# Turning three of ten probability blocks by DMA instead of TensorE in an attention and mixture-of-experts kernel

## Chip, cores and metric

The kernel runs on one core of a Trainium2 chip. The metric is the device time of one execution in microseconds; the number quoted for a kernel is the median of its timed runs. The engines are TensorE (PE, with its weight loads as PEld), VectorE (DVE), ScalarE (ACT), GpSimd (POOL) and SyncE (SP), which issues most of the DMAs.

## What is computed

Eight samples of 512 tokens and 256 features pass through one block with adaptive layer norms (LN1, LN2), causal attention with 16 heads on 4 key heads, and a mixture of 15 experts plus a shared one, of which each token takes two. Everything is wanted at fp32 accuracy.

```python
h = _layernorm(x) * (1 + ca) + sa
x = x + ga * attention(h)        # RoPE, causal softmax(q k^T / sqrt(128)) v, output projection
h = _layernorm(x) * (1 + cb) + sb
x = x + gb * (routed experts(h) + shared expert(h))
```

## The kernel before

Every engine has its own instruction stream, written by hand, with waits on semaphores between them. A product of fp32 accuracy is made of three f16 products (`split_product`, L1264 to L1268): each operand is kept as a high and a low half, ScalarE casts the high half, VectorE subtracts it to get the low half. In the loops a sample is `b` (0 to 7) and a head is `h` (0 to 15); `H` counts heads over all samples.

A sample has two stages. In **`project_phase(b)`** chunk n (0 to 19: 4 of keys, 16 of queries) is projected by TensorE, multiplied by cosine and sine on VectorE (`rot_products`, L914), turned by two SyncE DMAs that swap partition halves (`swap_halves`, L416 and L417), summed by GpSimd (`rope_sum`, L549) and split into halves (ScalarE L682, VectorE L919). Between the chunks lie the four value chunks (`V_AT`), whose low halves VectorE makes in `values_lo` (L924) and so frees their PSUM bank; the scores of heads 0, 1 and 2 (`S_AT` at n = 11, 14, 17); LN1 of the next sample on VectorE (`modulate_first`, `modulate_first_rest`, at n = 7 to 11); and the output projection of the sample before. Chunks 0 to 3 of sample b + 1 are done in the last rounds of sample b's attention.

**`attention(b)`** has one round for each head. In round h, TensorE makes the scores of head h + 3 (`AHEAD = 3`), turns the ten 128 by 128 blocks of the lower triangle of head h + 1's probabilities with transposes into PSUM (`transpose_p`, L1370), and multiplies head h's turned probabilities by the values (`attend`). VectorE takes the maxima of the scores (L932), the low halves of the turned probabilities (L943), the low half of head h's result (`head_lo`, L948) and, when all four exponentials of head h + 3 are there, the reciprocals of their sums (`inverse`, L937). ScalarE takes the high halves of the turned blocks (`transposed_p`, L703, one evacuation of 512, one of 512 and one of 256 columns), three of the four exponentials of head h + 3 (L696, `STRIPS[:3]`), head h's high half (`head_hi`, L708), and the fourth exponential (256 columns). GpSimd waits for the reciprocals and scales head h + 3's probabilities in place (`normalise`, L559): four instructions of 512, 128, 384 and 256 columns. In rounds 13 to 15 no head is left to score. For samples 1 to 7, GpSimd also does LN2's small steps in round 0 (`inverse_std`, `mean_shift`) and its scaling and shift in rounds 2 and 3 (`modulate`, L539, L543).

TensorE's order in round h makes a ring with ScalarE: the last score strip (256 columns) goes into the bank that ScalarE's fourth exponential of the head before must have read (`E_DONE`), the transposes stand behind it, and ScalarE's next round begins with the first turned group. Probabilities lie in `pr` with four slots (`h % GRP`).

At the start, SyncE loads x of sample 0 (L387), the weights, and, when the weights are split, all of the other seven samples' x in one DMA of 3,584 KB (L408); the swaps of chunks 0 to 3 stand behind it in the same queue. After the eight samples come the weights of the experts and the expert tiles, which the change doesn't touch.

Of the kernel before, what the change touches and what calls it, by code (L numbers as in the profile page):

```python
# [7 lines left out]
def adaln_moe_kernel(nc, x, c_t, wmod, wqkv_t, wo_t, gate_t, w13_t, w2_t, rope, tabc, tokc, out):  # L8
# [48 lines left out]
    RSLOTS = 4  # L57
    STAGES = 4
# [8 lines left out]
    PT_AT = [0, 512, 1024, 896]  # L67

    ctx = ExitStack()
    with ctx:  # L70
# [115 lines left out]
        wst = [pr[:, :, :].rearrange("p a b -> p (a b)")[:, 6 * D:6 * D + NPROJ],  # L186
# [3 lines left out]
        mrow = pr[0:B, :, :].rearrange("p a b -> p (a b)")[:, 0:6 * D]  # L190
# [13 lines left out]
        x0_loaded, x_loaded = sem("x0_loaded"), sem("x_loaded")  # L204
# [28 lines left out]
        exp_done = sem("exp_done")  # L233
        probs_transposed, probs_t_hi = sem("probs_transposed"), sem("probs_t_hi")
# [39 lines left out]
        PTB = 3  # L274
# [19 lines left out]
        PT_BANK = [(3, 0), (4, 0), (5, 0), (4, 384)]  # L294
        PT_EVAC = [(3, 0, 512), (4, 512, 512), (5, 1024, 256)]
# [16 lines left out]
        S_AT = {11: 0, 14: 1, 17: 2}  # L312
        ROT_AT = {1: 16, 2: 17, 3: 18, 7: 19}
# [68 lines left out]
        def _(sp):  # L382
# [25 lines left out]
            sp.dma_start(xs[:, TT:, :], xd[:, TT:, :]).then_inc(x_loaded, 16)  # L408
# [9 lines left out]

            sp.wait_ge(ln1_done, TT)
# [3 lines left out]
            for b in range(B):  # L423
                for n in range(NKV, NQK):
                    swap_halves(b, n)
                if b > 0:
                    sp.wait_ge(ln2_done, b * TT)
                    mod_rows(rb, b, 2, 3, rows_b_loaded)
                    sp.dma_start(hsh[:, (b - 1) * TT:b * TT, :], hm_b[:, :, 0:D]).then_inc(shared_rows_stored, 16)
                if b + 1 < B:  # L430
                    sp.wait_ge(ln1_done, (b + 2) * TT)
                    if b + 2 < B:
                        mod_rows(ra, b + 2, 0, 2, rows_a_loaded)
                    for n in range(NKV):
                        swap_halves(b + 1, n)
# [55 lines left out]
        def _(pool):  # L491
# [87 lines left out]
            def project_phase(b):  # L579
# [3 lines left out]
                for n in range(NKV - 1 if b > 0 else 0, NQK):  # L583
# [76 lines left out]
        def _(act):  # L660
# [63 lines left out]
            def project_phase(b):  # L724

                for n in range(NQK - 2):
# [3 lines left out]
                    if n + 2 in S_AT:  # L730
                        exps(b, S_AT[n + 2])
                transposed_p(b, 0)

            def attention(b):

                for h in range(NH):
# [14 lines left out]
                    if h < 2:  # L751
                        rot_hi(b, NQK - 2 + h)
# [47 lines left out]
        def _(dve):  # L800
# [786 lines left out]
```

## Time and profile before

| | us |
|---|---|
| median of 3 runs | 1499.46 (1497.42 to 1500.32) |
| the profiled execution, time | 1504.14 |
| its span, first to last instruction | 1502.5 |
| PE busy | 1316.5 (88%) |
| DVE busy | 1272.4 (85%) |
| POOL busy | 863.3 (57%) |
| ACT busy | 791.1 (53%) |

Busy time is the union of an engine's instructions. Matmuls are pipelined and their ends modelled, so two that follow each other with a short gap still look busy without a break; the gap is seen in the start times and in the waits of the weight loads (PEld). "Mean ns" is the length of one instruction, of which the last part can overlap the next one. A row's bracket gives the idle time of the engine ahead of it and who ended it.

### The profile page before, as it was taken

What the parts mean: (1) busy time and instruction counts of PE and PEld (TensorE: products, weight loads), DVE (VectorE), ACT (ScalarE), POOL (GpSimd) and SP (SyncE); (2) the same over time, 40 slices, a digit from 0 to 9 for tenths busy, and PEclk for the clock granted to TensorE, in tenths of its full rate; (3) what the DMA queues carried; (4) which work ended last, traced back from release to release, by engine and by line L of the source; (5) the groups of instructions that cost most, each with busy time, mean ns of one, the idle gap of its engine ahead of it and who ended that gap; (6) DMA issues with size and microseconds to landing.
All of it is one profiled execution on the core that took longest, in us unless ns stands there. A gap on an engine that the chain in (4) does not pass through costs nothing. (4 is left out here: it accounts for less than half of the span.)

```text
span 1502.5 us, 29471 instructions
## 1 busy us (share of the span) xinstructions
PE 1316.5 (88%) x9791; PEld 904.4 (60%) x9791; DVE 1272.4 (85%) x2908; ACT 791.1 (53%) x2207; POOL 863.3 (57%) x1072
## 2 busy tenths in 40 slices
PE   3579999999999999999999999999999339999960
PEld 0146666666666666566656665666667328888850
DVE  5698888898889988988988898888886668999968
ACT  3147637843783477358536843883587124444420
POOL 0365457656856684677478656856775050255555
PEclk7799999999999999999999999999999769999985
DMA  6530031123003310421131123104223262344437
GB/s 235 170 82 1 17 85 42 33 64 92 20 29 92 78 33 8 106 57 33 36 99 36 33 68 88 39 1 110 61 69 133 69 186 75 91 128 129 126 107 267
DMA packets 78639, 121.31 MB, mean 81 GB/s; under 512 B 11695, under 2 KB 49714, under 8 KB 77372
## 3 DMA queue, kind: packets, MB, share of 16 engines
q1 hardware_dynamic: 66588, 96.18, 23.9%
q0 software_dynamic: 7680, 19.06, 3.7%
q10 hardware_dynamic: 4224, 4.19, 0.8%
q8 instruction: 82, 1.34, 0.4%
q14 instruction: 65, 0.53, 0.1%
HBM read 49.96 MB, written 29.57 MB: 53 GB/s over the span
## 5 line engine op out<-in xcount | busy, mean ns | idle before, releaser
L559 POOL TENSOR_TENSOR pr<-pr,rinv 128x512 f32<-128x512 f32 (+3 forms) x512 | 365.4, 744 | 178.1 <-DVE rinv L937 178.1
L549 POOL TENSOR_TENSOR rot<-rot,rt 128x512 f32<-128x512 f32 x160 | 209.6, 1313 | 228.4 <-DMA rt<-rot 227.6
L696 ACT ACTIVATE pr<-ps,negm 128x512 f32<-128x512 f32 (+3 forms) x512 | 269.9, 545 | 57.9 <-DVE negm L932 57.8
L703 ACT ACTIVATE pt_hi<-ps 128x512 f16<-128x512 f32 (+1 forms) x384 | 174.8, 527 | 117.7 <-PE ps L1370 115.9
L914 DVE TENSOR_TENSOR rot<-ps,ropes 128x1024 f32<-128x1024 f32 x160 | 194.8, 1223 | 46.9 <-PE ps L1268 39.7
L682 ACT CAST qk_hi<-rot 128x512 f16<-128x512 f32 x160 | 99.2, 620 | 237.4 <-POOL rot L549 237.3
L943 DVE SCALAR_TENSOR_TENSOR pt_lo<-ps,pt_hi 128x512 f16<-128x512 f32 (+1 forms) x384 | 215.5, 594 | 10.2 <-ACT pt_hi L703 7.3
L932 DVE TENSOR_REDUCE negm<-ps 128x1 f32<-128x512 f32 (+3 forms) x512 | 222.6, 480 | 0.0
L1370 PE MATMUL ps<-ident,pr 128*128 128x128 f32 x1280 | 165.7, 277 | 20.3 <-POOL pr L559 14.3
L1266 PE MATMUL ps<-qk_hi 128*128 128x512 f16 (+3 forms) x512 | 155.0, 303 | 6.3 <-ACT pr L696 5.2
L1370 PEld LDWEIGHTS ps<-ident,pr 128*128 128x128 f32 x1280 | 141.8, 143 | 29.7 <-POOL pr L559 16.0
L919 DVE TENSOR_TENSOR qk_lo<-rot,qk_hi 128x512 f16<-128x512 f32 x160 | 145.7, 910 | 12.5 <-ACT qk_hi L682 12.5
L1266 PE MATMUL ps<-pt_hi,v_hi 128*128 128x512 f16 (+3 forms) x512 | 154.2, 301 | 0.1
L1267 PE MATMUL ps<-pt_lo,v_hi 128*128 128x512 f16 (+3 forms) x512 | 154.0, 301 | 0.0
L1268 PE MATMUL ps<-qk_hi,qk_lo 128*128 128x512 f16 (+3 forms) x512 | 153.2, 299 | 0.0
L1267 PE MATMUL ps<-qk_lo,qk_hi 128*128 128x512 f16 (+3 forms) x512 | 153.2, 299 | 0.0
L948 DVE SCALAR_TENSOR_TENSOR qk_lo<-ps,qk_hi 128x512 f16<-128x512 f32 x128 | 88.5, 692 | 73.8 <-ACT qk_hi L708 73.8
L1268 PE MATMUL ps<-pt_hi,v_lo 128*128 128x512 f16 (+3 forms) x512 | 146.9, 300 | 0.0
L1266 PE MATMUL ps<-wo_hi,qk_hi 128*128 128x256 f16 x512 | 140.4, 274 | 0.0
L1267 PE MATMUL ps<-wo_lo,qk_hi 128*128 128x256 f16 x512 | 140.4, 274 | 0.0
L1268 PE MATMUL ps<-wo_hi,qk_lo 128*128 128x256 f16 x512 | 140.4, 274 | 0.0
L1266 PE MATMUL ps<-hT_hi,wqkv_hi 128*128 128x512 f16 x320 | 123.2, 385 | 19.0 <-DVE rot L914 17.5
(197 smaller groups left out, 3053.0 us busy)
## 6 DMA issues: line engine op xcount, KB each, us to landing
rt<-rot SPq DMA_DIRECT2D x320, 128.0 KB, 2.3
xt<-expert_in SPq DMA_DIRECT2D x80, 130.0 KB, 2.1
yk<-results SPq DMA_DIRECT2D x16, 512.0 KB, 6.8
stage<-w_t SPq DMA_DIRECT2D x4, 1408.0 KB
expert_in<-hm_b SPq DMA_DIRECT2D x8, 512.0 KB, 5.6
xt<-expert_in SPq DMA_DIRECT2D x32, 128.0 KB, 2.2
out<-yo ACTq DMA_DIRECT2D x8, 512.0 KB, 5.3
xs<-x SPq DMA_DIRECT2D x1, 3584.0 KB, 13.3
```

What stands on the lines that cost most here:

```text
L549: nc.gpsimd.tensor_tensor(rt1[:, r, :], rt1[:, r, :], rt2[:, r, :], ALU.subtract).then_inc(qk_rotated, 1)
L559: last = nc.gpsimd.tensor_tensor(p, p, rinv[:, slot, i:i + 1].to_broadcast([128, w]), ALU.mult)
L696: nc.scalar.activation(pr[:, slot, P_AT[i]:P_AT[i] + w], ps[:, bank, col:col + w], ACT.Exp, bias=negm[:, slot, i:i + 1], accum_out=rsum[:, ...
L703: nc.scalar.activation(pt_hi[:, h % 2, at:at + w], ps[:, bank, 0:w], ACT.Copy, scale=PSCALE).then_inc(probs_t_hi, 1)
L914: nc.vector.tensor_tensor(rot[:, r, :, :], ps[:, chunk_bank(n), :].unsqueeze(1).to_broadcast([128, 2, S]), ropes[:, :, :], ALU.mult).then_ ...
L919: nc.vector.tensor_tensor(qk_lo[:, n, :], rt1[:, n % RSLOTS, :], qk_hi[:, n, :], ALU.subtract).then_inc(qk_lo_set, 1)
L932: nc.vector.tensor_reduce(negm[:, slot, i:i + 1], ps[:, bank, col:col + 128 * (i + 1)], AX.X, ALU.max, negate=True).then_inc(max_ready, 1)
L943: nc.vector.scalar_tensor_tensor(pt_lo[:, h % 2, at:at + w], ps[:, bank, 0:w], PSCALE, pt_hi[:, h % 2, at:at + w], ALU.mult, ALU.subtract) ...
L1266: nc.tensor.matmul(dst, a_hi, b_hi, start=first, stop=False, skip_group_check=True)
L1267: nc.tensor.matmul(dst, a_hi, b_lo, start=False, stop=False, skip_group_check=True)
L1268: return nc.tensor.matmul(dst, a_lo, b_hi, start=False, stop=last, skip_group_check=True)
L1370: last = nc.tensor.transpose(ps[:, bank, col + (i - j) * 128:col + (i - j + 1) * 128], pr[:, h % GRP, at:at + 128], ident[:, :])
```

## The change

- **Blocks.** Of the ten blocks of a head, TensorE still turns the seven of key blocks 0 and 1. The other three (key blocks 2 and 3 of query strips 2 and 3) are turned by one SyncE DMA transpose of 128 x 768 f16 elements (192 KB) for each head, SBUF to SBUF. For that GpSimd scales them by 1024 times the reciprocal, ScalarE casts the high half (`blocks_hi`, 256 and 128 columns), GpSimd subtracts it for the low half (`blocks_lo`, 256 and 128 columns).
- **Evacuation.** ScalarE and VectorE evacuate 512 and 384 columns instead of 512, 512 and 256.
- **Buffers.** `pr` has 3 slots instead of 4; the halves ahead of the turn (`pw`) have 3, the turned ones (`ptd`) 2, so the DMA of head h + 2 waits until head h's `attend` is done. The last part of `attend` waits for the DMA.
- **Order.** `values_lo` goes ahead of `rot_products`. LN1's steps are spread over n = 6 to 15. GpSimd's scaling of head 2 goes ahead of `rope_sum` of chunks 18 and 19, and so do both `x_add`. The 3,584 KB load becomes 512 KB at the old place and 3,072 KB behind the last swap of sample 0, ahead of the first DMA transpose. Some SBUF regions of the setup move.

```diff
+            def turn_blocks(b, h):
+                H = b * NH + h
+                sp.wait_ge(probs_lo, H + 1)
+                if H > 1:
+                    sp.wait_ge(pv_product, H - 1)
+                sp.dma_start_transpose(ptd[:, H % 2, :, :, :].rearrange("p n c q -> p (n c) q"),
+                                       pw[:, H % PSLOTS, :, :, :].rearrange("p n c q -> p (n c q)")).then_inc(blocks_turned[H % 2], 16)
...
                 for n in range(NKV, NQK):
                     swap_halves(b, n)
+                if b == 0:
+                    sp.dma_start(xs[:, 2 * TT:, :], xd[:, 2 * TT:, :]).then_inc(x_loaded, 16)
+                for h in range(NH):
+                    turn_blocks(b, h)
+                    if h == 0 and b + 2 < B:
+                        sp.wait_ge(ln1_done, (b + 2) * TT)
+                        mod_rows(ra, b + 2, 0, 2, rows_a_loaded)
+                    if h == 5 and b > 0:
+                        sp.wait_ge(ln2_done, b * TT)
+                        mod_rows(rb, b, 2, 3, rows_b_loaded)
+                        sp.dma_start(hsh[:, (b - 1) * TT:b * TT, :], hm_b[:, :, 0:D]).then_inc(shared_rows_stored, 16)
...
+                H, slot, s = b * NH + h, h % GRP, h % PSLOTS
+                pool.wait_ge(sum_inverted, H + 1)
+                nc.gpsimd.tensor_scalar(rinvk[:, slot, :], rinv[:, slot, :], PSCALE, 1.0, ALU.mult, ALU.mult).then_inc(inverse_scaled, 1)
+                for i in STRIPS:
+                    w = min(128 * (i + 1), 256)
+                    p = pr[:, s, P_AT[i]:P_AT[i] + w]
                     last = nc.gpsimd.tensor_tensor(p, p, rinv[:, slot, i:i + 1].to_broadcast([128, w]), ALU.mult)
                 last.then_inc(probs_ready, 1)
+                pool.wait_ge(inverse_scaled, H + 1)
+                for i in (3, 2):
+                    w = 128 * (i - 1)
+                    p = pr[:, s, P_AT[i] + 256:P_AT[i] + 256 + w]
+                    last = nc.gpsimd.tensor_tensor(p, p, rinvk[:, slot, i:i + 1].to_broadcast([128, w]), ALU.mult)
+                last.then_inc(blocks_scaled, 1)
...
             def attention(b):
                 for h in range(NH):
+                    if h + 2 < NH:
+                        blocks_lo(b, h + 2)
                     if h + AHEAD < NH:
                         normalise(b, h + AHEAD)
...
+            def blocks_hi(b, h):
+                H, s = b * NH + h, h % PSLOTS
+                act.wait_ge(blocks_scaled, H + 1)
+                if H >= PSLOTS:
+                    act.wait_ge(blocks_turned[(H - PSLOTS) % 2], 16 * ((H - PSLOTS) // 2 + 1))
+                for i in (3, 2):
+                    n = i - 2
+                    p = pr[:, s, P_AT[i] + 256:P_AT[i] + 256 + 128 * (n + 1)].rearrange("p (n q) -> p n q", q=128)
+                    last = nc.scalar.copy(pw[:, H % PSLOTS, n:2 * n + 1, 0, :], p)
+                last.then_inc(probs_hi, 1)
...
                     if h + AHEAD < NH:
                         exps(b, h + AHEAD, STRIPS[:3])
+                    if h + 2 < NH:
+                        blocks_hi(b, h + 2)
                     head_hi(b, h)
                     if h + AHEAD < NH:
                         exps(b, h + AHEAD, STRIPS[3:])
...
-                for j in range(TT):
-                    pe.wait_ge(probs_t_lo, H * PTB + (1, 2, 3, 3)[j])
+                for j in range(2):
+                    pe.wait_ge(probs_t_lo, H * PTB + j + 1)
...
+                pe.wait_ge(blocks_turned[r], 16 * (H // 2 + 1))
+                for j, n in ((2, slice(0, 2)), (3, slice(2, 3))):
+                    end = split_product(ps[:, 6 + r, 128 * j:512].rearrange("p (n q) -> p n q", q=128), v_hi[:, j, vs],
+                                        v_lo[:, j, vs], ptd[:, r, n, 0, :], ptd[:, r, n, 1, :], False, j == TT - 1)
                 end.then_inc(pv_product, 1)
```

In the order of GpSimd's and ScalarE's project phase:

```diff
+LN1_FIRST, LN1_REST = {6: 0, 7: 1, 9: 2, 12: 3}, {8: 0, 10: 1, 13: 2, 15: 3}
...
                     if n == 12:
                         normalise(b, 0)
+                    if n == 14:
+                        blocks_lo(b, 0)
                     if n == 15:
                         normalise(b, 1)
-                    if b > 0 and n in (17, 18):
-                        x_add(b - 1, n - 17)
-                normalise(b, 2)
+                    if n == 17:
+                        if b > 0:
+                            x_add(b - 1, 0)
+                            x_add(b - 1, 1)
+                        normalise(b, 2)
+                        blocks_lo(b, 1)
```

## Rows read from the trace of the kernel before

**Rows 1.** Busy us in an attention stage: PE, PEld, DVE, ACT, POOL; clock, DMA.
```profile
810.00:882.00 72.00, 71.20 (x565) 48.31 (x564) 62.50 (x160) 56.00 (x168) 42.87 (x62) 0.99 0.08 22
```

**Rows 2.** The waits: engine, line, waited for; us in total, times, longest.
```profile
ACT pt_hi L703 <- PE ps L1370: 115.9, 95, 3.9
PEld ps L1266 <- ACT pr L696: 49.9, 173, 0.4
PE ps L1266 <- DVE v_lo L924: 14.9, 10, 2.5
PE ps L1370 <- POOL pr L559: 14.3, 8, 2.7
```

**Rows 3.** The timeline of round 8 of sample 4: start us, us, engine, line.
```profile
705.50 0.17 DVE L937 RECIPROCAL rinv<-rsum 128x4 f32<-128x4 f32 x1
705.75 3.11 POOL L559 TENSOR_TENSOR pr<-pr,rinv 128x512 f32<-128x512 f32 x4 [2.37 <-DVE rinv L937]
705.77 1.26 PE L1370 MATMUL ps<-ident,pr 128*128 128x128 f32 x10
706.41 1.36 ACT L703 ACTIVATE pt_hi<-ps 128x512 f16<-128x512 f32 x3
709.21 0.63 ACT L708 ACTIVATE qk_hi<-ps 128x512 f16<-128x512 f32 x1
709.87 0.69 DVE L948 SCALAR_TENSOR_TENSOR qk_lo<-ps,qk_hi 128x512 f16<-128x512 f32 x1 [0.49 <-ACT qk_hi L708]
710.48 0.17 DVE L937 RECIPROCAL rinv<-rsum 128x4 f32<-128x4 f32 x1
710.72 1.04 POOL L559 TENSOR_TENSOR pr<-pr,rinv 128x512 f32<-128x512 f32 x1 [1.86 <-DVE rinv L937]
```

**Rows 4.** Groups by line and shape, 693 to 730 us: busy us, mean ns.
```profile
L559 POOL TENSOR_TENSOR pr<-pr,rinv 128x256 f32<-128x256 f32 x8 | 4.9, 612 | 0.0
L559 POOL TENSOR_TENSOR pr<-pr,rinv 128x128 f32<-128x128 f32 x7 | 2.8, 398 | 0.0
```

**Rows 5.** The timeline of POOL, SP and DVE where sample 4's attention begins.
```profile
658.94 1.74 POOL L530 TENSOR_TENSOR xs<-xs,xn 128x512 f32<-128x512 f32 x1
661.38 0.60 SPq L417 DMA_DIRECT2D rt<-rot  x1
662.52 1.27 POOL L549 TENSOR_TENSOR rot<-rot,rt 128x512 f32<-128x512 f32 x1 [1.85 <-DMA rt<-rot]
671.62 0.20 POOL L515 TENSOR_TENSOR vare<-mv,cst 128x4 f32<-128x4 f32 x1
673.22 0.20 POOL L524 TENSOR_TENSOR shift<-nmean,rstd 128x4 f32<-128x4 f32 x1
673.77 0.17 DVE L937 RECIPROCAL rinv<-rsum 128x4 f32<-128x4 f32 x1
695.34 0.17 DVE L937 RECIPROCAL rinv<-rsum 128x4 f32<-128x4 f32 x1
```

**Rows 6.** POOL's timeline in round 2 of sample 6: LN2's first half.
```profile
961.82 0.19 POOL L379 TENSOR_TENSOR carry<-ident 128x1 f32<-128x1 f32 x1
965.15 2.75 POOL L559 TENSOR_TENSOR pr<-pr,rinv 128x512 f32<-128x512 f32 x4
```

**Rows 7.** DMA issues by tile: KB each, median us from issue to landing.
```profile
rt<-rot SPq DMA_DIRECT2D x320, 128.0 KB, 2.3
yk<-results SPq DMA_DIRECT2D x16, 512.0 KB, 6.8
xs<-x SPq DMA_DIRECT2D x1, 3584.0 KB, 13.3
```

**Rows 8.** The timeline of sample 0: first low half, last swap, third part of `attend`.
```profile
56.57 1.08 DVE L919 TENSOR_TENSOR qk_lo<-rot,qk_hi 128x512 f16<-128x512 f32 x1 [12.54 <-ACT qk_hi L682]
105.81 0.59 SPq L417 DMA_DIRECT2D rt<-rot  x1
112.01 0.27 PE L1266 MATMUL ps<-pt_hi,v_hi 128*128 128x256 f16 x1
```

More of the change, by code:

```diff
@@ L57, in adaln_moe_kernel @@
     RSLOTS = 4
+    PSLOTS = 3
     STAGES = 4
@@ L66, in adaln_moe_kernel @@
     P_AT = [0, 128, 384, 768]
-    PT_AT = [0, 512, 1024, 896]
+    PT_AT = [0, 512]
+    PTW = 896
     ctx = ExitStack()
@@ L97, in adaln_moe_kernel @@
         v_lo = sb("v_lo", [128, TT, NKV * HD], f16, p1)
-        pr = sb("pr", [128, GRP, PW], fp32, p1)
-        pt_hi = sb("pt_hi", [128, 2, PW], f16, p1)
-        pt_lo = sb("pt_lo", [128, 2, PW], f16, p1)
+        pr = sb("pr", [128, PSLOTS, PW], fp32, p1)
+        pt_hi = sb("pt_hi", [128, 2, PTW], f16, p1)
+        pt_lo = sb("pt_lo", [128, 2, PTW], f16, p1)
+        pw = sb("pw", [128, PSLOTS, 3, 2, 128], f16, p1)
+        ptd = sb("ptd", [128, 2, 3, 2, 128], f16, p1)
+        rinvk = sb("rinvk", [128, GRP, TT], fp32, p1)
         qk_hi = sb("qk_hi", [128, NQK, S], f16, p1)
@@ L233, in adaln_moe_kernel @@
         exp_done = sem("exp_done")
+        inverse_scaled = sem("inverse_scaled")
+        blocks_scaled = sem("blocks_scaled")
+        probs_hi, probs_lo = sem("probs_hi"), sem("probs_lo")
+        blocks_turned = [sem("blocks_turned0"), sem("blocks_turned1")]
         probs_transposed, probs_t_hi = sem("probs_transposed"), sem("probs_t_hi")
@@ L731, in project_phase @@
                         exps(b, S_AT[n + 2])
+                    if n in (13, 16):
+                        blocks_hi(b, (n - 13) // 3)
                 transposed_p(b, 0)
@@ L965, in project_phase @@
                         rot_lo(b, n - RSLOTS)
+                    if n - 1 in V_AT:
+                        values_lo(b, V_AT[n - 1])
                     if n == 18 and b > 0:
@@ L1361, in transpose_p @@
                     pe.wait_ge(out_gated, b)
-                for j in (0, 1, 3, 2):
-                    bank, col = PT_BANK[j]
-                    if h > 0 and j != 3:
+                for j, (bank, at, w) in enumerate(PT_EVAC):
+                    if h > 0:
                         pe.wait_ge(probs_t_lo, (H - 1) * PTB + (j + 1))
-                    if h == 0 and j == 2:
-                        pe.wait_ge(rope_products, b * NQK + NQK - 2)
                     for i in range(j, TT):
                         at = P_AT[i] + 128 * j
-                        last = nc.tensor.transpose(ps[:, bank, col + (i - j) * 128:col + (i - j + 1) * 128],
-                                                   pr[:, h % GRP, at:at + 128], ident[:, :])
-                    if j != 1:
-                        last.then_inc(probs_transposed, 1)
+                        last = nc.tensor.transpose(ps[:, bank, (i - j) * 128:(i - j + 1) * 128],
+                                                   pr[:, h % PSLOTS, at:at + 128], ident[:, :])
+                    last.then_inc(probs_transposed, 1)
             def attend(b, h):
```

61 lines of the change are left out of this document (28 added, 33 removed).

## The prediction

> **What bounds the kernel now.** I read the busy time by stage, then the waits, then one round instruction by instruction. In an attention stage TensorE looks busy for 71.20 of 72 us [rows 1]. The ends of matmuls are modelled, so I ask the waits too: its weight loads wait for ScalarE's exponentials 173 times, 49.9 us in all, and ScalarE waits for the turned blocks 95 times, 115.9 us, about one wait a round [rows 2]. That is a ring. In a plain round, from one reciprocal to the next, 705.50 to 710.48, it takes 4.98 us [rows 3]: ScalarE works without a break from 706.41 on (turned blocks, three exponentials, the head's high half, the fourth exponential), then TensorE's last score strip and first transposes must pass before ScalarE goes on. GpSimd is no part of the ring: its four scalings take 2.75 to 3.11 us, then it idles about 1.9 us for the next reciprocal, and its result is wanted a round later [rows 3]. Outside the attention TensorE has two waits that the change aims at: 14.9 us for value low halves and 14.3 us for scaled probabilities [rows 2]. At the start VectorE stands 12.5 us because the first swaps lie behind the 3,584 KB load [rows 7, 8].
>
> **What comes off.** *Transposes.* Ten take 1.26 us with a last one of 0.27, so one costs 0.11 [rows 3]; three fewer are 0.33 us a head. In rounds with scores the ring, not TensorE's sum, sets the pace, so I count them only where TensorE leads: rounds 13 to 15 and the last transposes of the project phase, 4 x 0.33 = 1.3 us a sample, 10.6 in all. *VectorE's third evacuation* stood ahead of a wait of 0.49 us for `head_hi` [rows 3]: it lengthens that wait and gives nothing. *Values.* Of the 14.9 us I take 10 (bounds 0 and 14.9): VectorE has LN1 steps moved out of these rounds, but has them back at n = 12 to 15. *Third head.* The 14.3 us go as such; what is late next is worked out below. *Load of x.* VectorE's stall shrinks from 12.5 us to about 2 (the swap's 2.3, one sum of 1.3, one cast, against what lies ahead): 10.4 off [rows 5, 7, 8].
>
> **A new ring through GpSimd.** `blocks_hi(h+2)` stands in ScalarE's stream ahead of `head_hi(h)` and the fourth exponential, so the reciprocals of head h + 3 now wait for GpSimd's last scaling of head h + 2, and GpSimd's next scaling waits for those reciprocals. Its length:
> - GpSimd: four instructions of 256 columns and two of 128, 4 x 0.61 + 2 x 0.40 [rows 4], less 0.04 of overlap at each of five joints, is 3.04; the small scaling of the reciprocals, priced by small steps of 0.19 to 0.20 with overlap [rows 5, 6], 0.15. Together 3.2, where there were 2.75.
> - ScalarE: the two casts. Three evacuations of 1,280 columns take 1.36 [rows 3], so 384 columns are 0.41 if SBUF reads cost as PSUM reads do (up to 0.7). A hop of 0.06.
> - From the start of `head_hi` (709.21) to GpSimd's next start (710.72): 1.51, over `head_lo` and the reciprocal [rows 3].
>
> 3.2 + 0.06 + 0.41 + 1.51 = 5.18 against 4.98: 0.2 more in each plain round (bounds 0 and 0.6). The old ring stays as it was: ScalarE loses 384 columns of evacuation and gets 384 of casts. `blocks_lo` (0.61 + 0.40, overlapped 0.97; f16 operands may change that) fits into the 1.51. Where VectorE's SBUF work falls on a scaling (3.11 against 2.75, rounds 1, 2, 3 and 7) 0.36 is added [rows 3, 6]. The rounds with LN1's or LN2's evacuations have room on this ring.
>
> **The start of each attention** (sample 4, old clock, the upstream gain apart). GpSimd: two `x_add` from 658.94 to 662.0, head 2 to 665.2, `blocks_lo(1)` 666.2, two rope sums 668.7, `blocks_lo(2)` 669.7, head 3 to 672.9. So head 4's reciprocals come 0.06 + 0.41 + 1.27 = 1.75 later at 674.6, before at 673.77 [rows 5]. The wait that was removed is back as this one. Then LN2's four small steps, 1.8 (671.62 to 673.42), to 674.7, `blocks_lo(3)`, head 4 with 0.36 to 679.2, reciprocals of 5 at 681.0, head 5 to 684.8, LN2's first half 3.33 (961.82 to 965.15 [rows 6]) to 688.1, `blocks_lo(5)`, head 6 to 692.3, LN2's second half 3.1 to 695.4, `blocks_lo(6)`, head 7 to 699.6, reciprocals of head 8 at 701.4. Before: 695.34 [rows 5]. **6.1 us lost.** Before, LN2's steps lay in GpSimd's idle time; now `blocks_lo` and the next scaling queue behind them, and ScalarE, VectorE and TensorE behind these. Four more plain rounds, one with 0.36: 1.0.
>
> **The DMA.** `turn_blocks(0)` can start when the last swap is issued (662.0) and is wanted from about 663.6; 192 KB lies between a swap (128 KB, 2.3 us) and 512 KB (6.8 us) [rows 5, 7]. I take 4, nearer to the first. Head 0 is then done at 666.6 and head 3's reciprocals are there at 668.4; GpSimd isn't free for them before 669.7, so up to about 5 us cost nothing. Later heads have two rounds. A rule bears on this. The Trainium skill ("Advanced Engine Details and Errata", X-Bar Transpose (TRN2)) says that transposing DMAs run as fast as plain ones; by it the 4 us would be near 3, and the sum the same. For GpSimd, "GPSIMD Engine Reference", Engine selection, calls two-input elementwise work about twice as slow there as on VectorE, which speaks against giving it this work; the sum above uses the trace's lengths.
>
> In sample 0 the last swap is issued at 105.8; 10.4 earlier is 95.4 [rows 8]. Now 3,072 KB, 11.4 us by the 13.3 of 3,584 KB, stand ahead of the first turn [rows 7]. It lands near 109, `attend(0)` ends near 109.6, the third part began at 112.01 before. Carried through GpSimd to head 4's reciprocals: 2.8 earlier, not 10.4. Its plain rounds cost 2.0 + 1.1.
>
> **Sum.** Samples 1 to 7: 6.1 + 1.0 - 1.3 = 5.8, times 7 = 40.6. Values: -10. Sample 0: -2.8 + 3.1 - 1.3 = -1.0. Together +29.6 on a span of 1502.5; that execution took 1504.14, the median of the runs shown is 1499.46. 1499.46 + 29 = **1528 us**.
>
> **Rivals.**
> *The new ring doesn't bind* (the side of faster). If GpSimd's six scalings or the casts are shorter than the sum by over 0.2, and LN2's steps find room, the 14.9, 14.3, 10.6 and 2.8 count: up to 42 off, 1458; with half of it about 1480. For it: 5.18 against 4.98 is close. Against: between the reciprocals of heads 4 and 8 there were 21.6 us (673.77 to 695.34 [rows 5]), and four scalings, four `blocks_lo` and LN2's halves are 12.8 + 3.9 + 6.4 = 23.1 us of GpSimd, ring or no ring. 0.20.
> *The costs and gains cancel*: ring at 4.98, LN2 costing 3 a sample, all of the gains: 1499, same. 0.07.
> *The DMA is late*: 8 us instead of 4 adds 2.7 to each sample at `attend(0)`: 1549. It decides from 5.3 us on. 0.12.
> *The DMA queue is the bound*: from 5.2 us of queue time a head each excess is paid by 16 heads. At the 512 KB row's 6.8: (13 x 1.6 + 3 x 3.1) x 8 = 240, some 1768. Against: the same queue moves 128 KB swaps two at a time. 0.05. "VectorE: DVE Perf Modes" of the Trainium skill, The three transpose paths, gives 1309 ns for one 128 x 128 block by DMA. Six in a row would be an estimated 7.9 us a head, about 1880; no row here shows it.
> *The forecast*: 0.56, with its own range 1510 to 1548.
>
> **How the numbers follow.** A difference under 0.2% (3 us) can't be told from none. Faster 0.20, same 0.08, slower 0.72. The range 1484 to 1552 takes in half of the faster rival and the late DMA, and leaves out about 2 in 10.
>
> **What would show it.** The reciprocals (L937) 5.2 us apart in plain rounds and 7 to 8 in rounds 3 to 5; ScalarE waiting for GpSimd ahead of the `blocks_hi` casts; GpSimd's waits for reciprocals much smaller than the 1.86 us of a plain round [rows 3]; TensorE's waits for values near zero; the DMA transpose near 4 us. Wrong if ScalarE's casts start at once after its third exponential, or if TensorE waits for the turned blocks in many rounds.

## Result, and the profile after

The changed kernel takes 1567.09 us (1564.97 to 1568.96), the one before in the same session 1499.89: ratio 1.0448 [1.0426, 1.0469], so 67 us slower. I had predicted 28 us slower, 1528 in a range of 1484 to 1552. The direction held, the size didn't: the terms are compared one by one below. The page of the kernel after, with its busy times and DMA packets (before: span 1502.5 us, 78,639 packets, 11,695 of them under 512 B; POOL 863.3 us):

```profile
span 1567.3 us, 29952 instructions
PE 1282.5 (82%) x9407; PEld 867.6 (55%) x9407; DVE 1211.1 (77%) x2780; ACT 815.1 (52%) x2335; POOL 1066.9 (68%) x1712
DMA packets 181061, 146.51 MB, mean 93 GB/s; under 512 B 114111, under 2 KB 152130, under 8 KB 179788
```

GpSimd has 204 us more to do, TensorE 34 less. The waits after, to be read beside [rows 2]:

```profile
DVE qk_lo L1012 <- ACT qk_hi L768: 228.1, 127, 9.2
...
PEld ps L1330 <- ACT pr L744: 134.1, 166, 2.7
...
PE ps L1330 <- ACT pr L744: 94.7, 104, 2.4
...
ACT pw L757 <- POOL pr L587: 66.6, 61, 2.9
POOL pw L597 <- ACT pw L757: 64.3, 83, 2.4
...
POOL rinvk L577 <- DVE rinv L1001: 28.1, 76, 7.5
...
PE ps L1330 <- DMA ptd<-pw: 18.4, 10, 6.7
...
PE ps L1330 <- DVE run L1150: 8.6, 7, 2.1
...
PE ps L1349 <- POOL hm_b L565: 3.4, 7, 0.5
...
PE ps L1330 <- DVE v_lo L988: 0.9, 1, 0.9
...
PE ps L1431 <- POOL pr L581: 0.2, 1, 0.2
```

Three engines now wait for one another in a circle that starts at GpSimd's last scaling: ScalarE's casts wait for it, `head_lo` waits for ScalarE (73.8 us in all have become 228.1), the reciprocals stand behind `head_lo` in VectorE's stream, and GpSimd's next scaling waits for them. TensorE is held up beside it: the last score strip's weight loads wait for ScalarE (49.9 us have become 134.1). The two waits that the change aimed at are gone (the 14.3 us are 0.2, and of the 14.9 for values 0.9 are left).

The circle in one plain round (a round without LN1's or LN2's work), as [rows 3]:

```profile
740.16 2.11 POOL L581 TENSOR_TENSOR pr<-pr,rinv 128x256 f32<-128x256 f32 x4
...
742.23 0.97 POOL L587 TENSOR_TENSOR pr<-pr,rinvk 128x256 f32<-128x256 f32 x2
...
743.23 0.60 ACT L757 CAST pw<-pr 128x256 f16<-128x256 f32 x2 [0.48 <-POOL pr L587]
...
743.75 0.59 ACT L768 ACTIVATE qk_hi<-ps 128x512 f16<-128x512 f32 x1
...
744.36 0.69 DVE L1012 SCALAR_TENSOR_TENSOR qk_lo<-ps,qk_hi 128x512 f16<-128x512 f32 x1 [1.68 <-ACT qk_hi L768]
...
744.97 0.17 DVE L1001 RECIPROCAL rinv<-rsum 128x4 f32<-128x4 f32 x1
...
745.23 0.19 POOL L577 TENSOR_SCALAR rinvk<-rinv 128x4 f32<-128x4 f32 x1 [0.26 <-DVE rinv L1001]
```

From the four scalings to the next small one it is 5.07 us, and 0.27 lie between a small one's start and theirs: 5.34, where [rows 3] had 4.98 and I had added up 5.18. The scalings with the small one are 3.31 (I took 3.2), hop and casts 0.55 (0.47), the rest 1.48 (1.51).

The spans between reciprocals, summed from their start times in both timelines (L937 before, L1001 after), against my terms:

| us | before | after | difference | predicted |
|---|---|---|---|---|
| start to head 0 of sample 1 | 217.7 | 222.6 | +4.9 | -1.0 |
| samples 1 to 7, heads 0 to 3 | 198.6 | 206.0 | +7.4 | 0 |
| heads 3 to 8 | 202.8 | 243.7 | +40.9 | +42.7 |
| heads 8 to 15 | 254.2 | 268.0 | +13.8 | +7.0 |
| head 15 to the next head 0 (six times) | 272.7 | 267.1 | -5.6 | -17.8 |
| after the last | 356.6 | 360.0 | +3.4 | -1.3 |

Of the 64.8 us between the two spans, 61.4 lie ahead of the last reciprocal, in the eight samples, and the largest term came as worked out. GpSimd's queue in that stretch (sample 4, heads 4 to 8), from a timeline of POOL:

```profile
708.30 0.55 POOL L577 TENSOR_SCALAR rinvk<-rinv 128x4 f32<-128x4 f32 x1 [0.26 <-DVE rinv L1001]
708.92 2.11 POOL L581 TENSOR_TENSOR pr<-pr,rinv 128x256 f32<-128x256 f32 x4
...
712.07 1.41 POOL L561 TENSOR_TENSOR rt<-xn,rows_b 128x256 f32<-128x256 f32 x2
713.43 1.86 POOL L565 TENSOR_TENSOR hm_b<-rt,rows_b 128x256 f32<-128x256 f32 x2
715.25 1.05 POOL L597 TENSOR_TENSOR pw<-pr,pw 128x256 f16<-128x256 f32 x2
...
723.79 2.11 POOL L581 TENSOR_TENSOR pr<-pr,rinv 128x256 f32<-128x256 f32 x4
725.86 0.97 POOL L587 TENSOR_TENSOR pr<-pr,rinvk 128x256 f32<-128x256 f32 x2
727.55 1.05 POOL L597 TENSOR_TENSOR pw<-pr,pw 128x256 f16<-128x256 f32 x2 [0.71 <-ACT pw L757]
```

From 708.92 to 726.83 no gap of it reaches 0.1 us. The clock is not the cause. The windows view of samples 2 and 4 (heads 4 to 8), then of two stretches of 3 us in sample 4; columns as in [rows 1], the clock behind POOL's count:

```profile
406.75:433.92 27.17, 19.68 (x150) 12.85 (x149) 17.35 (x39) 20.40 (x60) 24.90 (x47) 1.00 0.28 64
701.43:728.61 27.18, 22.55 (x150) 14.49 (x149) 17.46 (x39) 20.52 (x60) 24.91 (x47) 0.87 0.28 64
719.40:722.40 3.00, 1.06 (x10) 1.03 (x11) 1.53 (x5) 1.57 (x6) 3.00 (x6) 1.00 0.00 0
722.40:725.40 3.00, 3.00 (x13) 1.66 (x12) 2.66 (x6) 2.67 (x8) 2.84 (x8) 0.50 0.61 144
```

In sample 4 TensorE, busy for 1.06 of 3 us, is granted 0.50, the 1.2 GHz level, in the next 3 us; sample 2 kept 2.4 GHz throughout. Both took 27.2 us, with 24.9 us of GpSimd.

### The profile page after: what moved, and what is told of

The parts are those of the page before. It is cut to its first block and busy times, and to the rows that moved or that the text cites. A ratio compares the mean times of both kernels' runs of the same rounds, so it can differ in the third digit from the quotient of the medians.

```text
span 1567.3 us, 29952 instructions
## 1 busy us (share of the span) xinstructions
PE 1282.5 (82%) x9407; PEld 867.6 (55%) x9407; DVE 1211.1 (77%) x2780; ACT 815.1 (52%) x2335; POOL 1066.9 (68%) x1712
## 2 busy tenths in 40 slices
DMA packets 181061, 146.51 MB, mean 93 GB/s; under 512 B 114111, under 2 KB 152130, under 8 KB 179788
## 5 line engine op out<-in xcount | busy, mean ns | idle before, releaser
L744 ACT ACTIVATE pr<-ps,negm 128x512 f32<-128x512 f32 (+3 forms) x512 | 265.2, 533 | 45.6 <-DVE negm L996 45.6
L581 POOL TENSOR_TENSOR pr<-pr,rinv 128x256 f32<-128x256 f32 (+1 forms) x512 | 273.1, 564 | 10.2
L1012 DVE SCALAR_TENSOR_TENSOR qk_lo<-ps,qk_hi 128x512 f16<-128x512 f32 x128 | 88.5, 691 | 228.1 <-ACT qk_hi L768 228.1
L597 POOL TENSOR_TENSOR pw<-pr,pw 128x256 f16<-128x256 f32 (+1 forms) x256 | 141.7, 574 | 64.3 <-ACT pw L757 64.3
L763 ACT ACTIVATE pt_hi<-ps 128x512 f16<-128x512 f32 (+1 forms) x256 | 125.4, 540 | 98.4 <-PE ps L1431 98.2
L1007 DVE SCALAR_TENSOR_TENSOR pt_lo<-ps,pt_hi 128x512 f16<-128x512 f32 (+1 forms) x256 | 146.8, 615 | 7.4 <-ACT pt_hi L763 4.9
L983 DVE TENSOR_TENSOR qk_lo<-rot,qk_hi 128x512 f16<-128x512 f32 x160 | 149.6, 935 | 3.1 <-ACT qk_hi L728 3.1
L1330 PEld LDWEIGHTS ps<-qk_hi 128*128 128x128 f16 x512 | 49.8, 97 | 157.9 <-ACT pr L744 134.1
L1431 PE MATMUL ps<-ident,pr 128*128 128x128 f32 x896 | 124.7, 281 | 13.8 <-DVE pt_lo L1007 12.8
L587 POOL TENSOR_TENSOR pr<-pr,rinvk 128x256 f32<-128x256 f32 (+1 forms) x256 | 126.3, 514 | 0.0
L1331 PE MATMUL ps<-hT_lo,wqkv_hi 128*128 128x512 f16 x320 | 122.6, 383 | 0.0
```

The source lines that it names most:

```text
L587: last = nc.gpsimd.tensor_tensor(p, p, rinvk[:, slot, i:i + 1].to_broadcast([128, w]), ALU.mult)
L597: last = nc.gpsimd.tensor_tensor(pw[:, H % PSLOTS, n:2 * n + 1, 1, :], p, pw[:, H % PSLOTS, n:2 * n + 1, 0, :], ALU.subtract)
L744: nc.scalar.activation(pr[:, h % PSLOTS, P_AT[i]:P_AT[i] + w], ps[:, bank, col:col + w], ACT.Exp, bias=negm[:, slot, i:i + 1], accum_out=r ...
L983: nc.vector.tensor_tensor(qk_lo[:, n, :], rt1[:, n % RSLOTS, :], qk_hi[:, n, :], ALU.subtract).then_inc(qk_lo_set, 1)
L1007: nc.vector.scalar_tensor_tensor(pt_lo[:, h % 2, at:at + w], ps[:, bank, 0:w], PSCALE, pt_hi[:, h % 2, at:at + w], ALU.mult, ALU.subtract) ...
L1330: nc.tensor.matmul(dst, a_hi, b_hi, start=first, stop=False, skip_group_check=True)
```

## Experiments

Each is compared with the kernel before in its own session. "Heads 4 to 8" and the like are means over samples 1 to 6 of the time between these reciprocals (heads 4 to 8: before 21.5, after 27.1), sums are over samples 1 to 7. Where a run is set against the kernel after, the difference is that of the medians; they come from different sessions, and the ratios give differences that are up to 4 us larger or smaller.

**1. The orders alone.** The kernel before, with the load split, LN1's steps, `values_lo`, head 2's scaling and `x_add` where the change puts them:

```diff
-            sp.dma_start(xs[:, TT:, :], xd[:, TT:, :]).then_inc(x_loaded, 16)
+            sp.dma_start(xs[:, TT:2 * TT, :], xd[:, TT:2 * TT, :]).then_inc(x1_loaded, 16)
...
+                if b == 0:
+                    sp.dma_start(xs[:, 2 * TT:, :], xd[:, 2 * TT:, :]).then_inc(x_loaded, 16)
```

> The kernel before with the orders alone: the load of x split into 512 KB and, behind the last swap of sample 0, 3,072 KB; LN1's steps at n = 6 to 15; values_lo ahead of rot_products; GpSimd's scaling of head 2 and both x_add ahead of rope_sum of chunks 18 and 19. No block is turned by DMA. Theory (the turned blocks cost, the orders gain): the load gives 10.4 us, as no turn stands behind the 3,072 KB; the values give up to 14.9 and most likely 10; the third head's scaling gives some of its 14.3. Together 20 to 35 us off: about 1470, the blocks part then costs about 90 us for itself. Rival (the orders cost in themselves, because LN1's steps on VectorE at n = 12 to 15 and x_add ahead of the rope sums delay the start of the attention): the time is within 5 us of before, or above it, and the blocks part costs about 65.

1468.03 us, ratio 0.9771 [0.9748, 0.9795]: 34 us faster, at the upper end of what was expected. The orders gain 34, so turning the blocks costs about 100. By stretches: up to head 0 of sample 1 -8.3, heads 0 to 3 -2.0, heads 3 to 8 -13.5 (the third head's 14.3 us of waits), head 15 to the next -12.7 (the values). TensorE's waits for the values fell from 14.9 to 0.9 us, those for scaled probabilities from 14.3 to 0.4.

**2 to 4. Which part of the turned blocks.** Three edits of the kernel after.

```diff
-                    if h + 2 < NH:
-                        blocks_hi(b, h + 2)
                     head_hi(b, h)
                     if h + AHEAD < NH:
                         exps(b, h + AHEAD, STRIPS[3:])
+                    if h + 2 < NH:
+                        blocks_hi(b, h + 2)
```

> The kernel after with one move: blocks_hi(h + 2) stands behind the fourth exponential in ScalarE's stream, not ahead of head_hi(h). The same work is done on every engine. Theory (the ring through GpSimd: scaling, casts, head_hi, head_lo, reciprocals, scaling): the casts leave the path from the scaling to the next reciprocals. GpSimd's cycle is then blocks_lo 1.05 + scaling 3.3 + the casts and hops about 0.6 = 4.95, so plain rounds fall from 5.34 to 4.95 to 5.0, and the chain of heads 4 to 8 loses nothing but these 0.4 each: 15 to 35 us less than after, about 1540. Rival 1 (GpSimd's amount of work is the cost): no change, within 5 us of 1567. Rival 2 (the turned blocks become late, as the cast starts later and the DMA with it): above 1567, and TensorE waits for the DMA in plain rounds.

1548.29 us, ratio 1.0310 [1.0286, 1.0334]: 19 us less than after. Heads 12 to 15 fell from 16.5 to 14.9, and plain rounds lie between 4.6 and 5.2 (the one between heads 10 and 11, with the scaling that takes 0.36 longer, rose to 6.4). But heads 4 to 8 stayed at 27.3, which I hadn't expected: there GpSimd's queue sets the pace, and a later cast adds a wait to it. LN2's rows now come late to TensorE, in both rounds (3.4 us in 7 waits after):

```profile
PE ps L1349 <- POOL hm_b L565: 23.1, 14, 2.0
```

```diff
-                    w = min(128 * (i + 1), 256)
+                    w = 128 * (i + 1)
...
-                for i in (3, 2):
-                    w = 128 * (i - 1)
-                    p = pr[:, s, P_AT[i] + 256:P_AT[i] + 256 + w]
-                    last = nc.gpsimd.tensor_tensor(p, p, rinvk[:, slot, i:i + 1].to_broadcast([128, w]), ALU.mult)
```

> The kernel after with GpSimd's work of before in the scaling: four instructions over the full widths, no scaling of the reciprocals by 1024 and no second group; the blocks that go by DMA lack the factor 1024, so the output is not the reference's. Casts, blocks_lo and the DMA stay. Theory (the ring through GpSimd): the ring is about 0.55 us shorter (3.31 becomes 2.75), 4.8, less than the old ring of 5.0, so plain rounds fall from 5.34 to about 5.0 and the chain of heads 4 to 8 by 4 x 0.55 = 2.2 us: 8 x (7 x 0.35 + 2.2 + 1.5) about 40 us less, some 1525. Rival (the ring is not through GpSimd's scaling but through the DMA or through ScalarE's amount of work): within 5 us of 1567.

1526.78 us, ratio 1.0167 [1.0142, 1.0192]: 40 us less than after, as expected. Plain rounds 5.1, heads 3 to 8 together 30 us less over the seven samples.

```diff
-                sp.dma_start_transpose(ptd[:, H % 2, :, :, :].rearrange("p n c q -> p (n c) q"),
+                sp.dma_start(ptd[:, H % 2, :, :, :].rearrange("p n c q -> p (n c) q"),
```

> The kernel after with a plain DMA of the same 192 KB in place of the DMA transpose: the three blocks arrive unturned, so the output is not the reference's; waits and order are as they were. Theory (the turn's own length costs nothing beyond sample 0, as it lies in two rounds' time): within 5 us of 1567, whichever of the two is shorter. Rival (the turn's 2.5 us or its many small packets slow the kernel, by lateness or by contention at SBUF or in SyncE's issue of 1.2 us): 10 us or more less than 1567, and GpSimd's and VectorE's instructions shorter.

1566.96 us, ratio 1.0427 [1.0401, 1.0454]: no change from 1.0448. Turning the blocks on the way costs nothing over copying them; what any DMA there costs, this run doesn't tell. DMA issues of after, then of the plain copy (us to landing last):

```profile
ptd<-pw SPq DMA_TRANSPOSE x128, 2.6
```

```profile
ptd<-pw SPq DMA_DIRECT2D x128, 192.0 KB, 2.1
```

**5 and 6. The low halves on VectorE.** First that alone, then with all that should free GpSimd: four full-width scalings, ScalarE's cast multiplying by 1024, casts late. Shown are the lines of the low halves and of the cast.

```diff
-                pool.wait_ge(probs_hi, H + 1)
+                dve.wait_ge(probs_hi, H + 1)
...
-                    last = nc.gpsimd.tensor_tensor(pw[:, H % PSLOTS, n:2 * n + 1, 1, :], p, pw[:, H % PSLOTS, n:2 * n + 1, 0, :],
+                    last = nc.vector.tensor_tensor(pw[:, H % PSLOTS, n:2 * n + 1, 1, :], p, pw[:, H % PSLOTS, n:2 * n + 1, 0, :],
```

> The kernel after with blocks_lo on VectorE (ahead of head_lo) instead of GpSimd; the casts stay ahead of head_hi. GpSimd loses 1.05 us a head. Theory (two different costs: a ring through GpSimd's scaling, casts, head_hi, head_lo and reciprocals in plain rounds; GpSimd's queue of work, the scalings, blocks_lo and LN2, between the reciprocals of heads 3 and 8): blocks_lo is not in the ring, as it lies beside head_hi and head_lo, so plain rounds stay at 5.3 to 5.4; between heads 3 and 8 five blocks_lo leave the queue, 3 to 5 us a sample, 20 to 35 in all: about 1538. Rival (one cost, GpSimd's busy time): plain rounds fall too, to about 5.0, and the time to 1510 or less. Rival 2 (VectorE becomes the bound, as blocks_lo stands ahead of head_lo there): plain rounds above 5.5, no gain.

1555.58 us, ratio 1.0352 [1.0333, 1.0370]: two costs, as expected. Plain rounds stayed at 5.4, heads 3 to 8 lost 28 us over the samples; but heads 0 to 3 rose by 14, as VectorE has more to do in the project phase. Net 12 us less instead of 29.

```diff
+                    last = nc.vector.scalar_tensor_tensor(pw[:, H % PSLOTS, n:2 * n + 1, 1, :], p, PSCALE,
+                                                          pw[:, H % PSLOTS, n:2 * n + 1, 0, :], ALU.mult, ALU.subtract)
...
+                    last = nc.scalar.activation(pw[:, H % PSLOTS, n:2 * n + 1, 0, :], p, ACT.Copy, scale=PSCALE)
```

> The kernel after with GpSimd's work as before: four scalings over the full widths; ScalarE's casts multiply by 1024 themselves and stand behind the fourth exponential; VectorE makes the low halves from the product with 1024, at the start of the next round, where its third evacuation was. The same is computed. Theory: no ring through GpSimd is left, and its queue is that of before; the round is the old ring's 5.0, rounds 13 to 15 gain up to 1.3 us a sample by the three transposes, and the orders' 33.7 us stay: 1458 to 1472. Rival (the turn by DMA itself, the third slot of pr or the casts in ScalarE cost): plain rounds stay above 5.1 and the time above 1490.

1529.92 us, ratio 1.0192 [1.0173, 1.0210]. Missed by about 60: no ring and no queue of GpSimd is left, yet it is far above the orders alone, at a time that the rival named (above 1490). VectorE's groups by shape, of this kernel and of the kernel before:

```profile
L987 DVE SCALAR_TENSOR_TENSOR pw<-pr,pw 128x128 f16<-128x128 f32 x128 | 90.4, 706 | 0.0
L987 DVE SCALAR_TENSOR_TENSOR pw<-pr,pw 128x256 f16<-128x256 f32 x128 | 85.2, 666 | 0.3 <-ACT pw L734 0.3
```

```profile
L943 DVE SCALAR_TENSOR_TENSOR pt_lo<-ps,pt_hi 128x256 f16<-128x256 f32 x128 | 53.2, 416 | 0.0
```

1.37 us a head from SBUF, where the third evacuation, which it replaces, took 0.42 from PSUM. 128 columns take longer than 256, so the length isn't work. One more kernel settles it.

**7. The same without these low halves** from the fourth head on.

```diff
                 H, s = b * NH + h, h % PSLOTS
+                if H >= PSLOTS:
+                    return
                 dve.wait_ge(probs_hi, H + 1)
```

> The kernel e6_all without the low halves of the DMA-turned blocks from the fourth head on: VectorE does not make them and old ones are turned, so the output is not the reference's. Casts, the 192 KB turn and all else stay. Theory (what e6_all has left over the orders alone, 62 us, is VectorE's low halves, 0.28 to 1.53 us an instruction from SBUF beside GpSimd's where an evacuation of 256 columns from PSUM took 0.41, and 8 us of the first turn behind the load): about 1478 to 1485. Rival (the casts on ScalarE, the third slot of pr or the turn itself cost the rest): above 1505.

1469.79 us, ratio 0.9814 [0.9791, 0.9836]: 60 us less than with them (57 by the ratios). The waits for these halves go with them, so the run prices both together: nearly all of what was left. Against the orders alone the profiled executions have the same span (1465.9 and 1466.9 us) and the ratios differ by 6 us, so casts, turn and three slots of `pr` cost together at most some 6 us more than the shorter rounds give back. Windows view, heads 4 to 8 and 8 to 12 of sample 4, with them and then without:

```profile
685.84:708.41 22.57, 19.79 (x148) 12.87 (x148) 21.81 (x46) 20.23 (x61) 18.74 (x25) 1.00 0.29 70
708.41:729.71 21.30, 18.90 (x164) 12.70 (x164) 20.91 (x50) 17.70 (x61) 12.06 (x16) 1.00 0.21 45
```

```profile
652.13:673.78 21.65, 19.77 (x150) 12.87 (x149) 17.00 (x39) 19.96 (x62) 17.73 (x25) 1.00 0.26 70
673.78:693.63 19.85, 18.90 (x166) 12.72 (x165) 16.36 (x43) 17.25 (x61) 11.37 (x16) 1.00 0.37 52
```

VectorE is busy for 20.91 of 21.30 us with them: it has become the bound. Without them a plain round of sample 0 takes 4.6 us, less than the 4.98 of [rows 3]. ScalarE's evacuation is 0.98 us instead of 1.36, and the casts fall into its wait for TensorE's transposes:

```profile
142.90 0.51 ACT L722 ACTIVATE pr<-ps,negm 128x256 f32<-128x256 f32 x1
...
143.35 0.65 ACT L735 ACTIVATE pw<-pr 128x256 f16<-128x256 f32 x2
144.60 0.60 ACT L741 ACTIVATE pt_hi<-ps 128x512 f16<-128x512 f32 x1 [0.59 <-PE ps L1427]
```

**8 and 9. More LN2 work for GpSimd**, in the kernel before and in the one after.

```diff
                     pool.wait_ge(shared_rows_stored, b * 16 + 16)
+                    nc.gpsimd.tensor_tensor(spare[:, :], hc[:, i, :], rows_b[:, 1, :], ALU.add).then_inc(spare_done, 1)
                     nc.gpsimd.tensor_tensor(hm_b[:, i, 0:D], hc[:, i, :], rows_b[:, 1, :], ALU.add).then_inc(ln2_done, 1)
```

> The kernel before with four more additions of 128 x 256 on GpSimd in LN2's modulate (0.72 us each, 2.9 a sample, 20 us of GpSimd's time in all; their result goes to a spare buffer). Theory (before, GpSimd has some 2.4 us to spare between the reciprocals of heads 4 and 8): 0 to 7 us more than before. Rival (LN2's work on GpSimd costs its length in either kernel): 20 us more.

> The kernel after with the same four additions in LN2's modulate. Theory (GpSimd's queue is the bound between the reciprocals of heads 3 and 8): the whole 2.9 us a sample, 20 to 24 us more than 1567, and the reciprocals of heads 6 to 8 that much later. Rival (the ring of the plain rounds alone costs, GpSimd has room in rounds 2 and 3): under 8 us more.

1519.92 us, 1.0124 [1.0101, 1.0146], on before, and 1589.87, 1.0578 [1.0557, 1.0600], on after: 18 and 23 us more (the second is 20 by the ratios). The expectation for the second held, the one for the first fell: LN2's work on GpSimd had no room in the kernel before either. TensorE's wait for LN2's rows, before and then with the additions, tells why:

```profile
PE ps L1285 <- POOL hm_b L543: 2.2, 7, 0.3
```

```profile
PE ps L1290 <- POOL hm_b L548: 20.9, 14, 1.7
```

They were due just in time, 0.3 us late. The 1.9 us for which GpSimd idles in a plain round [rows 3] aren't there in the rounds with LN2: in sample 4 of the kernel before its instructions follow one another from 679.32 to 693.92 us, with no gap of 0.1 us.

**10. The load in pieces.** The kernel after, with 512 KB behind each of the turns of heads 0 to 5 of sample 0.

```diff
                 for h in range(NH):
                     turn_blocks(b, h)
+                    if b == 0 and h < 6:
+                        sp.dma_start(xs[:, (2 + h) * TT:(3 + h) * TT, :], xd[:, (2 + h) * TT:(3 + h) * TT, :]).then_inc(x_loaded, 16)
```

> The kernel after with the 3,072 KB load of x in six pieces of 512 KB, one behind each of the turns of heads 0 to 5 of sample 0, instead of one piece ahead of the first turn. Theory (in sample 0 the first turn waits for the load, 36.3 us from the reciprocals of head 0 to those of head 3, against 29.9 where no turn follows the load and 29.3 in the later samples of after): that stretch falls to 30 or 31 and the time by 5 to 6 us, to about 1561. Rival (GpSimd's queue is late there anyway): within 2 us of 1567. Rival 2 (a piece ahead of each turn makes the turns late in plain rounds): above 1567.

1559.69 us, ratio 1.0403 [1.0386, 1.0420]: 7 less. Sample 0's heads 0 to 3 fell from 36.3 to 29.5.

**11. The last cast late**, in round 13 alone.

```diff
-                    if h + 2 < NH:
+                    if h + AHEAD < NH:
                         blocks_hi(b, h + 2)
                     head_hi(b, h)
+                    if h + AHEAD == NH:
+                        blocks_hi(b, h + 2)
```

> The kernel after with one move in round 13 alone: blocks_hi(15) stands behind head_hi(13), not ahead of it. Theory (in round 13 the cast waits 2.9 us for GpSimd's scaling of head 15, head_hi(13), head_lo(13) and the router's running count stand behind it, and TensorE's attend(14) waits for that count: 1.1 us in each of samples 1 to 7): 7 to 9 us less than 1567, about 1559, and TensorE's wait for run is gone. Rival (behind that wait TensorE meets the next one, values or rotated chunks): within 2 us.

1559.43 us, ratio 1.0397 [1.0378, 1.0417]: 8 less, as expected. The chain that it cut, from the timeline of after:

```profile
770.42 0.60 ACT L757 CAST pw<-pr 128x256 f16<-128x256 f32 x2 [2.92 <-POOL pr L587]
770.93 0.59 ACT L768 ACTIVATE qk_hi<-ps 128x512 f16<-128x512 f32 x1
...
771.55 0.69 DVE L1012 SCALAR_TENSOR_TENSOR qk_lo<-ps,qk_hi 128x512 f16<-128x512 f32 x1 [3.04 <-ACT qk_hi L768]
...
772.40 0.17 DVE L1150 TENSOR_TENSOR run<-run,ps 128x15 f32<-128x15 f32 x1
...
772.63 0.39 PE L1330 MATMUL ps<-pt_hi,v_hi 128*128 128x512 f16 x1 [1.09 <-DVE run L1150]
```

**12. LN2 earlier.** The orders alone, with LN2's scaling spread over three rounds.

```diff
-                        if h in (2, 3):
-                            modulate(b - 1, h - 2)
+                        if h in (1, 2, 3):
+                            modulate(b - 1, {1: (0,), 2: (1,), 3: (2, 3)}[h])
```

> The kernel e1_orders (1468) with LN2's modulate spread over three rounds: tile 0 in round 1, tile 1 in round 2, tiles 2 and 3 in round 3 (two and two in rounds 2 and 3 before), and end_scatter in round 1. Theory (in the kernel before, GpSimd's queue is already the bound in the two rounds with LN2: heads 4 to 8 took 21.5 us against 19.9 in sample 0, and 2.9 us of added work cost 2.8 of them): heads 4 to 8 fall to 20.5 to 21, and the time by 3 to 6 us, to about 1463. Rival (the two rounds are long by VectorE's or TensorE's work of LN2): no change.

1465.11 us, ratio 0.9768 [0.9751, 0.9784], as fast as the orders alone (0.9771): no difference can be told. Both beat the kernel before and the one after. Heads 4 to 8 went from 21.4 to 21.1 only. So with the orders changed GpSimd's queue costs little there, 0.35 us a sample: the time from head 6 to head 7 fell from 5.81 to 5.46, and from head 7 to head 8 it stayed at 5.46. What is left over 5.0 is most likely the evacuations of LN2's turned rows on ScalarE and VectorE in rounds 4 and 5. LN1's rows have the same ones in rounds 10 and 11, and these rounds take 5.4 to 5.5, in sample 0 too, where GpSimd has no LN2 work.

**13. All remedies, everything computed.** The kernel after, GpSimd scaling four times by the 1024-fold reciprocals, casts late, load in pieces; `blocks_lo` on GpSimd.

```diff
-                for i in STRIPS:
-                    w = min(128 * (i + 1), 256)
+                pool.wait_ge(inverse_scaled, H + 1)
+                for i in STRIPS:
+                    w = 128 * (i + 1)
...
-                                         scale=PSCALE).then_inc(probs_t_hi, 1)
+                                         scale=1.0).then_inc(probs_t_hi, 1)
```

> The kernel after with everything computed, but: four full-width scalings on GpSimd by the 1024-fold reciprocals (so no second group; the evacuations multiply by 1), the casts behind the fourth exponential, the load of x in six pieces behind the turns. blocks_lo stays on GpSimd. Theory (all of the loss is where the single runs found it: ring, queue, load, last cast): plain rounds 4.6 to 4.8 as in e12_no_low_half; heads 4 to 8 still 24, as GpSimd has 1.05 us a head more than before; sample 0 some 7 us shorter: 1478 to 1492, faster than before, but not than the orders alone, as what TensorE's ring gains in plain rounds goes in the rounds with LN2. Rival (something else of the turned blocks costs, that no run took away): above 1500.

1509.93 us, ratio 1.0045 [1.0029, 1.0062]. Missed by 18, at a time that the rival named (above 1500). Plain rounds take 4.75 and sample 0 fell as expected, but heads 4 to 8 took 26.8, not 24, which is some 20 us in seven samples. I had taken 24 from a kernel with early casts. Late ones leave GpSimd idle where its queue is the bound:

```profile
669.61 2.75 POOL L582 TENSOR_TENSOR pr<-pr,rinvk 128x512 f32<-128x512 f32 x4
673.89 1.28 POOL L592 TENSOR_TENSOR pw<-pr,pw 128x256 f16<-128x256 f32 x2 [1.53 <-ACT pw L752]
```

Early casts cost in plain rounds, late ones in the rounds with LN2. From head 15 to the next head 0 this kernel takes 273.3 us, where the orders alone take 260.0 and the kernel after 267.1. Experiment 2, with late casts too, takes 276.0, but experiment 7, with late casts and no low halves, 259.6. Why stays open. A kernel that turns by DMA only the heads without LN2 wasn't tried.

## Why the prediction was right and wrong

Of the 64.8 us between the spans 29.6 were forecast. The other 35.2 are, by the table: from head 15 to the next head 0 12.2, heads 0 to 3 7.4, heads 8 to 15 6.8, sample 0 5.9, behind the last reciprocal 4.7, and -1.8 between heads 3 and 8.

**Right: a new ring through GpSimd binds**, and ends later than the old one. Experiments 2 and 3 each loosen it; 4 shows that it makes no difference whether the DMA turns or copies. The rivals of a late DMA and of a queue bound fell: the turn landed after 2.6 us, where 4 was taken and 5.3 would have decided. In samples 1 to 7 TensorE does wait 1.0 to 2.6 us for a first turn; plain copies cut most of these waits to 0.65, and the time stayed. The Trainium skill ("Advanced Engine Details and Errata", X-Bar Transpose (TRN2)) says that it runs as fast as a plain DMA; the trace nearly agrees, 2.6 against 2.1 us. The 1309 ns for one block of the Trainium skill's "VectorE: DVE Perf Modes", The three transpose paths, don't add up over six: they landed in 2.6 us, and the measurement decides.

**Right: the start of each attention.** 42.7 us predicted between heads 3 and 8, 40.9 measured, worked out instruction by instruction from GpSimd's queue. A part of the closeness is luck: LN2's second half takes 2.74 us from start to next scaling before and 2.72 after, where 3.1 stood, and the ring is 0.16 longer than written. The third head's gain was taken back as the step said: between heads 3 and 4 there were 52.1 us before, 39.3 in experiment 1, 53.6 after. It is the early casts' wait that takes it, as with late casts (experiment 2) there are 39.5. Its side remark was wrong: "LN2's steps lay in GpSimd's idle time" doesn't hold for its two halves of scaling and shift, as experiment 8 shows: GpSimd had no idle time there, and the rows were just in time.

**Wrong: the size of the ring.** The term 5.18 measured 5.34. So between heads 8 and 15 of sample 4 three rounds cost 0.2 to 0.4 each where I took 0.2, the one with 0.36 on top cost 0.7 (5.69 against 4.98), the two with LN1, taken as free, 0.1 to 0.2, and one got 0.14 shorter. Heads 8 to 15 cost 13.8 us in seven samples, not 7.0. The sum itself had a slip: four rounds of 0.2 and 0.36 are 1.16 a sample, not 1.0, which makes 8.1.

**Wrong: "where TensorE leads: rounds 13 to 15", -1.3 a sample, and -10 for the values.** This is the largest miss. Of -17.8, -5.6 came, and behind the last reciprocal +3.4 instead of -1.3. The values' gain was real: -12.7 in experiment 1. The transposes' gain was not: in round 13 the cast for head 15 waits 2.9 us for GpSimd, `head_hi`, `head_lo` and the router's count stand behind it, and `attend(14)` waits 1.1 us for that count. I had followed the new wait's effect on the reciprocals, but not in the rounds that have none, though what was queued behind it was the same. Experiment 11 gives 8 us for it, 4.6 from head 15 to the next head 0 and 3.1 behind the last reciprocal (356.9 where after has 360.0 and before 356.6; kernels with the casts and scalings of after lie between 358.1 and 361.2).

**Wrong: sample 0.** -1.0 predicted, +4.9 came. The load behind the last swap gave 10.1 of its 10.4 (VectorE's stall of 12.54 in [rows 8] became 3.07), but TensorE then waited up to 6.7 us for the first turn, and heads 0 to 4 took 43.4 us instead of 32.8 (35.2 in experiment 1): head 4 was 0.5 late and not 2.8 early. Experiment 10 gives 7 us for it. Its rounds then cost 4.9 instead of 3.1.

**Missed: heads 0 to 3**, +7.4, taken as 0. It lies between heads 2 and 3, which take 64.0 us where before has 53.2. Experiment 1 had 9.4 less than after over the whole stretch, so the turned blocks bring it. Experiment 7 (no low halves, but also four scalings and late casts) had 6.3 less; experiment 13, with the same scalings and late casts and every low half made by GpSimd, had 5.0 less, and late casts alone (experiment 2) 3.2. So the low halves aren't most of it, the place of the casts is a part, and the rest stays open.

## What to carry to other kernels

Work that leaves a busy engine for an idle one is paid by its place: sum the cycle of waits that it closes, and follow everything that is queued behind its wait, in rounds without the usual work too. Try orders alone before a new mechanism: here they gave 34 us and the mechanism cost 100, and still about 40 with every remedy in it (experiment 13). An engine with 40% idle time may have none in the one stretch where its result is due just in time; the wait of 0.3 us in seven places said so.

## What the runs showed of the hardware

The DMA transpose of 128 x 768 f16 from SBUF to SBUF landed in 2.6 us, against 2.1 for a plain copy, with its packets rising from 97,093 in the copy's kernel to 181,061, at no cost in time against the copy. The surprise was VectorE reading two operands from SBUF while GpSimd does the same. One tile's view in experiment 6 (min, median, max ns):

```profile
L987 DVE SCALAR_TENSOR_TENSOR pw<-pr,pw x256: 278/678/1530, 93.5 to 1175.9; 128x256 f16<-128x256 f32 x128
```

The same instruction takes 278 or 1530 ns, and most of the difference goes with what GpSimd does meanwhile. No instruction of GpSimd overlaps 31 of the 256: these take 414 to 421 ns for 256 columns, as the 416 from PSUM, and 278 to 291 for 128. The other 225 lie beside a working GpSimd: in the mean 699 and 767 ns, with 47 of them as short as the first ones. Two pairs of sample 4, the first beside a scaling, the second while GpSimd idles:

```profile
713.52 2.93 POOL L580 TENSOR_TENSOR pr<-pr,rinv 128x512 f32<-128x512 f32 x4 [1.88 <-DVE rinv L978]
714.98 1.63 DVE L987 SCALAR_TENSOR_TENSOR pw<-pr,pw 128x256 f16<-128x256 f32 x2
...
752.50 0.62 DVE L987 SCALAR_TENSOR_TENSOR pw<-pr,pw 128x256 f16<-128x256 f32 x2
```

By the Trainium skill ("SBUF — State Buffer", SBUF: two separate sides) a VectorE instruction with two SBUF inputs and a GpSimd instruction that reads SBUF share a pair of ports; the one that starts first holds it for its whole length, and the other waits. These lengths agree with it. So three blocks moved off TensorE cost 60 us on VectorE, which had 15% idle time.
